# Complex-state attention: value rows of four heads made once with their bias, and spread on lanes by products with a 0/1 pattern of 32 rows

## The chip, the cores and the metric

The kernel runs on one Trainium2 chip, on 8 cores at once, one batch element on each. The time is the device time in microseconds of the slowest core, for one execution of the whole program. Nothing passes between the cores.

## What is computed

An audio tower of four layers on a sequence of 367 frames with 128 features, per batch element. Only the first layer's attention is touched by the change. For normalised input `x` and 8 heads of width 32 it is, cut to what matters:

```
q = (x @ wq_w.T + wq_b).reshape(batch, length, H, 32)      # k and v alike
kv = einsum('blhi,blhj->blhij', k, v)
ph = phazor / abs(phazor) * exp(-abs(phazor))              # complex, one for each (head, i, j)
filt = ph ** t * phazor_init                               # t = 0 .. length - 1
conv = causal convolution over time of filt and kv
out_h = einsum('blhi,blhij->blhj', q, (conv + last_conv_init * ph ** (t + 1)).real)
out = out_h.reshape(batch, length, 256) @ wout_w.T + wout_b
```

So each head has 32 x 32 complex states, each driven by `k_i * v_j` with its own decay and turn per frame. Around this stand a tokenizer (a convolution over 9 taps and a squashing), an expert layer, a selective scan, a second expert layer, two more attentions, a wave feed-forward and a last expert layer, with a normalisation ahead of each.

## The kernel before

**Tiling.** The 1024 states of a head lie on 128 partitions ("lanes") by 8 tiles (`TILES`). A lane is a pair of one value index out of four and one key index out of 32; tile `t` holds the values 4t to 4t+3. In the last four tiles the two halves of the lanes are exchanged (`CROSSED`). Time runs along the free dimension, in 8 spans of 46 frames (`SPANS`, `SPAN`), and within a span the scan works on blocks of two frames. The loop has `steps` = 8 heads x 8 spans = 64 steps.

**The drive of the states.** `fill_k(h)` and `fill_q(h)` multiply the normalised input by weights that repeat the head's 32 keys on the four groups of lanes. ScalarE reads each with its bias into `k_rep`, `q_rep`. For the values, `lay_values` spreads the head's 32 columns of `wv` over the lanes: a weight of 128 x 128 for each tile, in `g.v_lanes` (two buffers). VectorE does this for heads 0 and 1 in the tokenizer, ScalarE for the others in `lay_v`. `fill_v(n)` (line 568) multiplies such a weight with the normalised input, and `make_u(n)` (line 913) on VectorE adds the bias `g.vbias` and multiplies by `k_rep`. There are 64 tiles of this kind, 8 ahead of the loop and the others in it, some ten tiles ahead of the step that reads them (`ahead`). The first 8 alternate between two PSUM banks, the later ones use one.

**A step.** GpSimd multiplies u by the drive table (`drive`, line 796), TensorE adds the pairs and exchanges halves with the identity in 64x64 pieces (`add_blocks`, line 580), VectorE scans (line 917), turns the states back (line 931), multiplies by q (line 956) what TensorE has added up (`add_parts`, line 596), makes one u (line 913) and carries the state into the next span (lines 940 and 945). GpSimd and ScalarE make the tables of the next heads in between. `sum_rows` (line 637) adds up over the keys.

**Values once more.** Terms of the same frame and of the frame before are computed apart. For them `fill_v_rep(group)` (line 604) makes the value rows of four heads as one product, the 128 columns of `wv` of that group, and `read_v_rep` on ScalarE adds a bias `g.v_rows_bias` by row into `v_rep`. `multiply_v` and `multiply_last_v` (lines 963 and 968) use them at the end of each group of four heads. The two row products stand in heads 0 and 4, at span 5.

**Order.** Each engine's program is written out by hand, with semaphores between them. All loads go through the SP queue in order: those of the tokenizer, then 14 for the attention (`phz_loaded`, among them three for `g.vbias`), then 11 small ones (`near_loaded`, the last eight of them `g.v_rows_bias`), then the exchange of the drive tables.

Of the kernel before, what the change touches and what calls it, by code (L numbers as in the profile page):

```python
# [15 lines left out]
ALU = mybir.AluOpType  # L16
# [23 lines left out]
STRIDE = 2  # L40
BLOCKS = SPAN // STRIDE
HEAD_GROUP = DIM // WIDTH
PHZ_LOADS, NEAR_LOADS = 14, 11
# [165 lines left out]
def tokenize(nc, g, early):  # L209
    lam = float(np.float32(1.0 / (1.0 + 1e-7)))  # L210
    eps = 1e-7
    with ExitStack() as ctx:
# [6 lines left out]
        scale, v, vn, th = (s.sb(n, [DIM, FRAMES]) for n in ("scale", "v", "vn", "th"))  # L219
        re_im, last = (s.sb(n, [DIM, 2, LANE_TILES]) for n in ("re_im", "last"))  # L220
# [91 lines left out]
        def _(dve):  # L312
# [57 lines left out]
            dve.wait_ge(g.phz_loaded, 16 * PHZ_LOADS)  # L370
            for h in range(2):
                lay_values(nc.vector.tensor_copy, g, g.v_lanes[h], h)
            dve.wait_ge(cleared, 4)
            norm.vector(dve)
# [69 lines left out]
def lay_values(copy, g, laid, h):  # L444

    own = g.wv[:, h * WIDTH:(h + 1) * WIDTH]
# [10 lines left out]
def phazor_attention(nc, g, later_loads):  # L457
# [37 lines left out]
    with ExitStack() as ctx:  # L495
# [13 lines left out]
        v_rep = s.sb("v_rep", [DIM, FRAMES])  # L509
        near_same = s.sb("near_same", [DIM, 2, FRAMES])  # L510
        near_last = s.sb("near_last", [DIM, 2, ODD])
        (pads_set, k_filled, k_read, q_filled, q_read, v_laid, v_filled, u_done, drive_done, decay_ready,
         scanned, carry_step, turned, z_ready, q_done, summed, out_copied, projected, table_step,
         levels_ready, odd_made, odd_ready, drives_made, added, paired, v_rep_filled, v_rep_read, near_step,
         same_done, same_summed, same_out, last_summed, last_out, drives_ready, crossed_even, crossed_odd) = (s.sem(n) for n in (
             "pads_set", "k_filled", "k_read", "q_filled", "q_read", "v_laid", "v_filled", "u_done", "drive_done",
             "decay_ready", "scanned", "carry_step", "turned", "z_ready", "q_done", "summed", "out_copied", "projected",
             "table_step", "levels_ready", "odd_made", "odd_ready", "drives_made", "added", "paired",
             "v_rep_filled", "v_rep_read", "near_step", "same_done", "same_summed", "same_out", "last_summed", "last_out",
             "drives_ready", "crossed_even", "crossed_odd"))  # L520
        crossed = (crossed_even, crossed_odd)
        block = g.chapter.block
# [19 lines left out]
        def _(pe):  # L542
            g.chapter.wait_for_stage_before(pe)

            def fill_k(h):
                if h < 2:
                    wait_from(pe, k_read, h)
                else:
                    pe.wait_ge(q_read, h - 1)
                    wait_from(pe, v_rep_read, (h + 1) // HEAD_GROUP)  # L550
                    wait_from(pe, last_out, (h - 2) // HEAD_GROUP)
# [3 lines left out]
            def fill_q(h):  # L555
                pe.wait_ge(k_read, min(h + 2, HEADS))
                wait_from(pe, q_read, h)
                wait_from(pe, v_rep_read, (h + 2) // HEAD_GROUP if h else 0)
# [4 lines left out]
            def fill_v(n):  # L563
                h, t = divmod(n, TILES)
                if t == 0:
                    wait_from(pe, v_laid, h - 1)
                wait_from(pe, u_done, n - 1 if n < TILES else n)
                nc.tensor.matmul(g.ps[:, v_bank(n), 0:FRAMES], g.v_lanes[h % 2][:, t, :], g.normed[:, 0:FRAMES],  # L568
# [32 lines left out]
            def fill_v_rep(group):  # L601

                pe.wait_ge(q_read, group * HEAD_GROUP + 2)
                nc.tensor.matmul(g.ps[:, KQ_BANK, 0:FRAMES], g.wv[:, group * DIM:(group + 1) * DIM], g.normed[:, 0:FRAMES],
                                 start=True, stop=True).then_inc(v_rep_filled, 1)
# [40 lines left out]
            half, three_quarters = SPANS // 2 * SPAN, SPANS * 3 // 4 * SPAN  # L646
            fill_k(0)
# [8 lines left out]
            for n in range(steps):  # L656
# [11 lines left out]
                if c == 5 and h % HEAD_GROUP == 0:  # L668
                    fill_v_rep(h // HEAD_GROUP)
# [28 lines left out]
        def _(act):  # L698

            def lay_v(h):  # L700

                act.wait_ge(v_filled, (h - 1) * TILES)
                lay_values(nc.scalar.copy, g, g.v_lanes[h % 2], h).then_inc(v_laid, 1)

# [20 lines left out]
            def read_v_rep(group):  # L725

                act.wait_ge(v_rep_filled, group + 1)
                act.wait_ge(g.near_loaded, 16 * NEAR_LOADS)
                wait_from(act, last_out, group)
                nc.scalar.activation(v_rep[:, :], g.ps[:, KQ_BANK, 0:FRAMES], ACT.Identity,  # L730
                                     bias=g.v_rows_bias[:, group:group + 1]).then_inc(v_rep_read, 1)
# [24 lines left out]
            for n in range(steps):  # L756
                h, c = divmod(n, SPANS)
                pair, at = divmod(n, 2 * SPANS)
                if c == 0 and h + 2 < HEADS:
                    lay_v(h + 2)  # L760
# [6 lines left out]
                if c == 5 and h % HEAD_GROUP == 0:  # L767
                    read_v_rep(h // HEAD_GROUP)
# [1675 lines left out]
```

## Time and profile before

| | us |
|---|---|
| median of 2 runs (lowest, highest) | 648.16 (647.1, 649.22) |
| the profiled execution | 646.7 |
| its span on the slowest core (core 3) | 644.9 |
| spans of the 8 cores | 638.6 to 644.9 |
| busy on core 3: TensorE, VectorE, ScalarE, GpSimd | 522.1, 466.2, 311.7, 261.8 |

The span runs from the first to the last instruction of a core; the execution's own time has the launch around it. Busy times overlap. A matmul in fp32 stands in the trace as two passes, so 64 tiles are 128 matmuls, and the ends of matmuls are modelled. The granted clock is a share of 2.4 GHz: 1.00 is the upper level, 0.50 the lower one of 1.2 GHz, and a figure between them is a mean over a stretch.

### The profile page before, as it was taken

Reading aid. Unit: us, or ns where it says so; the run is one execution under the profiler, and the core shown is the slowest. Engines: PE = TensorE matmul, PEld = TensorE weight load, DVE = VectorE, ACT = ScalarE, POOL = GpSimd, SP = SyncE. Lnnn points to the kernel's source line nnn. Section 1 sums busy time; section 2 is a strip of 40 time slices with the busy share of each in tenths; the row PEclk is TensorE's granted clock in tenths of the full one; section 3 lists DMA queues with packets and bytes.
Section 4 is the critical chain, followed back from the end, with each engine's and each line's share of the span. In section 5 each row is a group of like instructions: output and inputs, shape, how many; then the busy total and the mean of one; then the engine's idle time right before and its main releaser. Section 6 shows DMA issues by size and latency. Waiting matters only on the chain. (4 is left out here: it accounts for less than half of the span.)

```text
span 644.9 us, 11212 instructions; the slowest of 8 cores (638.6 to 644.9 us)
## 1 busy us (share of the span) xinstructions
PE 522.1 (81%) x4124; PEld 307.1 (48%) x4124; DVE 466.2 (72%) x887; ACT 311.7 (48%) x725; POOL 261.8 (41%) x291
## 2 busy tenths in 40 slices
PE   6869979899999778981776789998997477779993
PEld 3635445455544445550333346887544111167782
DVE  6768999999999975739999973786524999333111
ACT  4461965745740004256556533541143899944540
POOL 4997899988875622008566621110300000000000
PEclk9989999999999999996899999998869555578996
DMA  6104000000010007700000000000420000000000
GB/s 135 29 1 129 17 14 14 6 22 2 1 25 2 2 2 202 216 1 0 1 0 1 1 1 1 2 0 2 164 99 1 1 1 2 0 0 1 1 1 12
DMA packets 12968, 17.89 MB, mean 28 GB/s; under 512 B 6417, under 2 KB 11506, under 8 KB 12146
## 3 DMA queue, kind: packets, MB, share of 16 engines
q1 hardware_dynamic: 12914, 17.18, 9.5%
q8 instruction: 33, 0.54, 0.4%
q14 instruction: 21, 0.17, 0.1%
HBM read 15.48 MB, written 0.19 MB: 24 GB/s over the span
## 5 line engine op out<-in xcount | busy, mean ns | idle before, releaser
L796 POOL TENSOR_TENSOR phz_driven<-phz_u,phz_drive 128x736 f32<-128x736 f32 x64 | 103.5, 1621 | 24.2 <-PE ps L580 21.8
L596 PE MATMUL ps<-phz_back,ident 64*64 64x184 f32 x1024 | 54.9, 328 | 15.1 <-DVE phz_z L956 14.8
L917 DVE TENSOR_TENSOR_SCAN ps<-phz_decays,ps 128x400 f32<-128x400 f32 x64 | 63.7, 995 | 2.6
L580 PE MATMUL ps<-phz_driven,ident 64*64 64x184 f32 x1024 | 57.6, 338 | 9.6 <-POOL phz_driven L796 7.1
L1349 POOL TENSOR_TENSOR ssm_h<-ssm_u,ssm_b_lane 128x734 f32<-128x734 f32 x31 | 50.5, 1631 | 25.8 <-DVE ssm_hc L1416 19.2
L2015 PE MATMUL ps<-wave_wav,wave_pick 128*32 128x367 f32 x256 | 42.8, 819 | 22.5 <-ACT wave_wav L2037 22.5
L931 DVE TENSOR_TENSOR phz_back<-ps,phz_turn 128x736 f32<-128x736 f32 x64 | 59.2, 924 | 2.2
L568 PE MATMUL ps<-normed,phz_v_lanes 128*128 128x367 f32 x128 | 56.2, 526 | 3.2 <-DVE phz_u L913 3.1
L580 PEld LDWEIGHTS ps<-phz_driven,ident 64*64 64x64 f32 x1024 | 34.4, 134 | 45.1 <-POOL phz_driven L796 22.0
L196 ACT ACTIVATE phz_prod<-phz_turn,phz_starts 128x46 f32<-128x46 f32 x224 | 52.2, 332 | 6.1 <-POOL phz_turn L133 6.1
L1427 DVE TENSOR_TENSOR_SCAN ssm_h<-ps,ssm_h 128x734 f32<-128x734 f32 x32 | 53.5, 1676 | 0.8 <-POOL ssm_h L1349 0.8
L596 PEld LDWEIGHTS ps<-phz_back,ident 64*64 64x64 f32 x1024 | 36.0, 133 | 31.3 <-DVE phz_back L931 23.0
L1514 PEld LDWEIGHTS ps<-moe_w,moe_hid 128*128 128x128 f32 x384 | 45.1, 192 | 3.3
L1271 PE MATMUL ps<-ssm_hc,ident 128*128 128x367 f32 x128 | 46.0, 483 | 0.0
L1514 PE MATMUL ps<-moe_w,moe_hid 128*128 128x128 f32 x384 | 45.1, 275 | 0.0
L2122 POOL MEMSET win_mask<- 128x256 f32 x1 | 0.3, 311 | 109.0 <-DVE hidden L2097 109.0
L1504 PE MATMUL ps<-normed,moe_w 128*128 128x367 f32 x128 | 42.6, 476 | 0.5 <-DVE normed L440 0.5
L1559 ACT ACTIVATE moe_hid<-ps,moe_b 128x367 f32<-128x367 f32 x64 | 33.6, 564 | 19.2 <-PE ps L1504 18.2
L913 DVE SCALAR_TENSOR_TENSOR phz_u<-ps,phz_vb,phz_k_rep 128x367 f32<-128x367 f32 x64 | 37.8, 592 | 5.6 <-PE ps L568 5.3
L2015 PEld LDWEIGHTS ps<-wave_wav,wave_pick 128*32 128x32 f32 x256 | 9.6, 159 | 54.6 <-ACT wave_wav L2037 32.2
L1253 PE MATMUL ps<-ssm_bc_parts,ssm_pick_bf 96*128 96x367 bf16 x32 | 10.6, 332 | 29.0 <-DVE ssm_hc L1416 25.3
L956 DVE TENSOR_TENSOR phz_z<-ps,phz_q_rep 128x368 f32<-128x368 f32 x64 | 33.9, 530 | 0.0
(436 smaller groups left out, 1015.4 us busy)
## 6 DMA issues: line engine op xcount, KB each, us to landing
moe_w<-in_moe_w SPq DMA_DIRECT2D x4, 2048.0 KB
moe_w<-in_moe_w SPq DMA_DIRECT2D x2, 1024.0 KB, 6.3
phz_drive<-phz_drive SPq DMA_DIRECT2D x16, 92.0 KB, 2.3
phz_wk<-in_wk_w SPq DMA_DIRECT2D x1, 512.0 KB
phz_wq<-in_wq_w SPq DMA_DIRECT2D x1, 512.0 KB
moe_gamma<-in_moe_gamma SPq DMA_DIRECT2D x1, 512.0 KB
moe_b<-in_moe_b SPq DMA_DIRECT2D x1, 512.0 KB
tok_w<-in_tok_kernel SPq DMA_DIRECT2D x1, 256.0 KB, 3.6
```

Source lines behind the costliest of these rows:

```text
L196: ins = self.nc.scalar.activation(self.in_block(self.prod[c], p)[:, :, tile, :], self.in_block(self.turn, p)[:, :, tile, :], ACT.Copy, sca ...
L568: nc.tensor.matmul(g.ps[:, v_bank(n), 0:FRAMES], g.v_lanes[h % 2][:, t, :], g.normed[:, 0:FRAMES], start=True, stop=True).then_inc(v_fille ...
L580: ins = nc.tensor.matmul(rows_of_blocks()[to * HALF:(to + 1) * HALF, x, :, :, TERMS:].rearrange("p a k c -> p k a c"), g.ident[rows, rows] ...
L596: ins = nc.tensor.matmul(out[to * HALF:(to + 1) * HALF, :].rearrange("p (a c) -> p a c", c=SPAN), g.ident[rows, rows], back[n % 2][rows, x ...
L796: nc.gpsimd.tensor_tensor(driven[n % 2][:, :, :, :], u[h % 2][:, :, c * SPAN:(c + 1) * SPAN].unsqueeze(1).broadcast_to(shape), g.drive_tab ...
L917: nc.vector.tensor_tensor_scan(g.ps[:, STATE_BANK, 0:2 * SCANNED], decays[n // SPANS % 2][:, :, :, :].rearrange("p t k c -> p (t k c)"), b ...
L931: tt(back[n % 2][:, :, :, :, :].rearrange("p x a k (m q) -> p (x a) k m q", q=STRIDE), blocks, turns, ALU.mult).then_inc(turned, 1)
L1271: ins = nc.tensor.matmul(g.ps[:, Y_BANKS[k], 0:FRAMES], g.ident[:, :], hc[st % RING][:, k, :], start=(st == 0), stop=(st == states - 1))
L1349: nc.gpsimd.tensor_tensor(h[st % 4][:, :, :], u[:, :, :], b_lane[st % RING][:, :].unsqueeze(1).broadcast_to([DIM, parts, FRAMES]), ALU.mul ...
L1427: nc.vector.tensor_tensor_scan(flat, d_a[st % sides], flat, 0.0, ALU.mult, ALU.add).then_inc(scanned, 1)
L1514: ins = nc.tensor.matmul(out, hid[e % 2][:, k, c * DIM:(c + 1) * DIM], w.w2[:, e, k, :], start=(k == 0), stop=(k == inner - 1))
L2015: ins = nc.tensor.matmul(g.ps[group * rows:(group + 1) * rows, SUM_BANK, 0:FRAMES], g.wave_pick[:, part, n * rows:(n + 1) * rows], wav[b % ...
```

## The change

The value rows of four heads are made once as a product, now for both uses: `fill_rows(0)` at the start of the stage, `fill_rows(1)` at span 5 of head 1. The bias is added when they are read out of PSUM into `v_rows[group]`, by VectorE for the first group and by ScalarE for the second. `fill_v` then no longer multiplies the normalised input by a spread weight; it multiplies the 32 rows of its head in `v_rows` by a fixed pattern of zeros and ones, `g.lane_pick`, which repeats each value on its 32 lanes. The pattern is the same for each head and is laid once in the tokenizer, from sums over the identity. With the bias already in the rows, `make_u` becomes a product of two operands. The spread weights, their layout on VectorE and ScalarE, `g.vbias` and its three loads are gone. VectorE's wait for the attention's loads in the tokenizer is gone; TensorE waits for them at the start of the stage, and VectorE waits there for the small loads and for the first rows.

```diff
@@ -40,7 +40,7 @@
-PHZ_LOADS, NEAR_LOADS = 14, 11
+PHZ_LOADS, NEAR_LOADS = 11, 11
@@ -217,6 +217,7 @@
+        own_row = s.sb("own_row", [DIM, WIDTH])
@@ -367,10 +368,9 @@
-            dve.wait_ge(g.phz_loaded, 16 * PHZ_LOADS)
-            for h in range(2):
-                lay_values(nc.vector.tensor_copy, g, g.v_lanes[h], h)
...
+            done(nc.vector.tensor_reduce(own_row[:, :], g.ident[:, :].rearrange("p (h j) -> p j h", j=WIDTH), AX_X, ALU.add))
+            lay_on_lanes(nc.vector.tensor_copy, g.lane_pick, own_row)
@@ -441,9 +441,8 @@
-def lay_values(copy, g, laid, h):
-    own = g.wv[:, h * WIDTH:(h + 1) * WIDTH]
+def lay_on_lanes(copy, laid, own):
@@ -506,19 +505,20 @@
-        v_rep = s.sb("v_rep", [DIM, FRAMES])
+        v_rows = [s.sb(f"v_rows{group}", [DIM, FRAMES]) for group in range(2)]
...
-        (pads_set, k_filled, k_read, q_filled, q_read, v_laid, v_filled, u_done, drive_done, decay_ready,
+        (pads_set, k_filled, k_read, q_filled, q_read, rows_filled, rows_read, late_rows_read, v_filled, u_done, drive_done, decay_ready,
...
-         levels_ready, odd_made, odd_ready, drives_made, added, paired, v_rep_filled, v_rep_read, near_step,
+         levels_ready, odd_made, odd_ready, drives_made, added, paired, near_step,
...
-             "pads_set", "k_filled", "k_read", "q_filled", "q_read", "v_laid", "v_filled", "u_done", "drive_done",
+             "pads_set", "k_filled", "k_read", "q_filled", "q_read", "rows_filled", "rows_read", "late_rows_read", "v_filled", "u_done", "drive_done",
...
-             "v_rep_filled", "v_rep_read", "near_step", "same_done", "same_summed", "same_out", "last_summed", "last_out",
+             "near_step", "same_done", "same_summed", "same_out", "last_summed", "last_out",
...
+        rows_ready = (rows_read, late_rows_read)
@@ -547,7 +547,7 @@
-                    wait_from(pe, v_rep_read, (h + 1) // HEAD_GROUP)
+                    pe.wait_ge(rows_ready[0 if h < HEAD_GROUP else 1], 1)
@@ -555,17 +555,20 @@
-                wait_from(pe, v_rep_read, (h + 2) // HEAD_GROUP if h else 0)
+                if h:
+                    pe.wait_ge(rows_ready[0 if h < HEAD_GROUP - 1 else 1], 1)
...
+                group, k = divmod(h, HEAD_GROUP)
+                rows = slice(k * WIDTH, (k + 1) * WIDTH)
...
-                    wait_from(pe, v_laid, h - 1)
+                    pe.wait_ge(rows_ready[group], 1)
...
-                nc.tensor.matmul(g.ps[:, v_bank(n), 0:FRAMES], g.v_lanes[h % 2][:, t, :], g.normed[:, 0:FRAMES],
+                nc.tensor.matmul(g.ps[:, v_bank(n), 0:FRAMES], g.lane_pick[rows, t, :], v_rows[group][rows, :],
@@ -598,11 +601,12 @@
-            def fill_v_rep(group):
-                pe.wait_ge(q_read, group * HEAD_GROUP + 2)
+            def fill_rows(group):
+                if group:
+                    pe.wait_ge(q_read, 3)
...
-                                 start=True, stop=True).then_inc(v_rep_filled, 1)
+                                 start=True, stop=True).then_inc(rows_filled, 1)
@@ -644,6 +648,8 @@
+            pe.wait_ge(g.phz_loaded, 16 * PHZ_LOADS)
+            fill_rows(0)
@@ -665,8 +671,8 @@
-                if c == 5 and h % HEAD_GROUP == 0:
-                    fill_v_rep(h // HEAD_GROUP)
+                if c == 5 and h == 1:
+                    fill_rows(1)
@@ -697,11 +703,6 @@
-            def lay_v(h):
-                act.wait_ge(v_filled, (h - 1) * TILES)
-                lay_values(nc.scalar.copy, g, g.v_lanes[h % 2], h).then_inc(v_laid, 1)
@@ -722,13 +723,11 @@
-            def read_v_rep(group):
-                act.wait_ge(v_rep_filled, group + 1)
-                act.wait_ge(g.near_loaded, 16 * NEAR_LOADS)
-                wait_from(act, last_out, group)
-                nc.scalar.activation(v_rep[:, :], g.ps[:, KQ_BANK, 0:FRAMES], ACT.Identity,
-                                     bias=g.v_rows_bias[:, group:group + 1]).then_inc(v_rep_read, 1)
+            def read_late_rows():
+                act.wait_ge(rows_filled, 2)
+                nc.scalar.activation(v_rows[1][:, :], g.ps[:, KQ_BANK, 0:FRAMES], ACT.Identity, bias=g.v_rows_bias[:, 1:2]
+                                     ).then_inc(late_rows_read, 1)
@@ -756,16 +755,14 @@
-                if c == 0 and h + 2 < HEADS:
-                    lay_v(h + 2)
...
-                if c == 5 and h % HEAD_GROUP == 0:
-                    read_v_rep(h // HEAD_GROUP)
+                if c == 5 and h == 1:
+                    read_late_rows()
@@ -910,8 +907,7 @@
-                stt(u[h % 2][:, t, 0:FRAMES], g.ps[:, v_bank(n), 0:FRAMES], g.vbias[:, n:n + 1],
-                    k_rep[h % 2][:, :], ALU.add, ALU.mult).then_inc(u_done, 1)
+                tt(u[h % 2][:, t, 0:FRAMES], g.ps[:, v_bank(n), 0:FRAMES], k_rep[h % 2][:, :], ALU.mult).then_inc(u_done, 1)
@@ -960,13 +956,18 @@
-                tt(near_same[:, group, :], g.ps[:, KQ_BANK, 0:FRAMES], v_rep[:, :], ALU.mult).then_inc(same_out, 1)
+                dve.wait_ge(rows_ready[group], 1)
+                tt(near_same[:, group, :], g.ps[:, KQ_BANK, 0:FRAMES], v_rows[group][:, :], ALU.mult).then_inc(same_out, 1)
...
-                tt(near_last[:, group, :], g.ps[:, KQ_BANK, 0:ODD], v_rep[:, 0:FRAMES - 1:STRIDE], ALU.mult).then_inc(last_out, 1)
+                tt(near_last[:, group, :], g.ps[:, KQ_BANK, 0:ODD], v_rows[group][:, 0:FRAMES - 1:STRIDE], ALU.mult).then_inc(last_out, 1)
+            dve.wait_ge(g.near_loaded, 16 * NEAR_LOADS)
+            dve.wait_ge(rows_filled, 1)
+            nc.vector.tensor_scalar(v_rows[0][:, :], g.ps[:, KQ_BANK, 0:FRAMES], g.v_rows_bias[:, 0:1], None, ALU.add
+                                    ).then_inc(rows_read, 1)
@@ -2253,19 +2254,15 @@
-            g.kbias, g.qbias, g.vbias = sb1("phz_kb", [DIM, HEADS]), sb1("phz_qb", [DIM, HEADS]), sb1("phz_vb", [DIM, LANE_TILES])
+            g.kbias, g.qbias = sb1("phz_kb", [DIM, HEADS]), sb1("phz_qb", [DIM, HEADS])
...
-            g.v_lanes = [sb1(f"phz_v_lanes{p}", [DIM, TILES, DIM]) for p in range(2)]
+            g.lane_pick = sb1("phz_lane_pick", [DIM, TILES, DIM])
...
-            of_v, on_lanes = (bias.rearrange("p (h x t) -> p h x t", x=2, t=TILES // 2) for bias in (g.d["wv_b"], g.vbias[:, :]))
-            v_bias = [(on_lanes[:, :, DIRECT, :], of_v[:, :, DIRECT, :]),
-                      (on_lanes[0:half, :, CROSSED, :], of_v[half:DIM, :, CROSSED, :]),
-                      (on_lanes[half:DIM, :, CROSSED, :], of_v[0:half, :, CROSSED, :])]
@@ -2276,7 +2273,7 @@
-                     + [(dst, src, g.phz_loaded) for dst, src in v_bias] + [(dst, src, g.near_loaded) for dst, src in near])
+                     + [(dst, src, g.near_loaded) for dst, src in near])
```

## Rows read from the trace of the kernel before

**Rows 1.** Busy time in stretches: stretch, length, each engine's busy us (instructions), clock, DMA.
```profile
80.00:100.00 20.00, 16.15 (x219) 9.11 (x216) 18.63 (x31) 10.81 (x44) 18.85 (x21) 1.00 0.05 12
...
200.00:220.00 20.00, 16.20 (x257) 9.24 (x251) 19.46 (x33) 0.57 (x1) 12.84 (x9) 1.00 0.01 2
220.00:240.00 20.00, 14.94 (x282) 8.46 (x274) 17.05 (x29) 0.04 (x1) 6.46 (x4) 1.00 0.01 2
```
**Rows 2.** Waits of VectorE from 60 to 216 us: total us, times, longest.
```profile
DVE ps L940 <- PE ps L580: 0.8, 3, 0.3
```
**Rows 3.** Timeline of VectorE within one step: start, duration, instruction.
```profile
98.27 0.53 DVE L956 TENSOR_TENSOR phz_z<-ps,phz_q_rep 128x368 f32<-128x368 f32 x1
...
98.72 0.59 DVE L913 SCALAR_TENSOR_TENSOR phz_u<-ps,phz_vb,phz_k_rep 128x367 f32<-128x367 f32 x1
...
99.22 0.20 DVE L940 TENSOR_TENSOR ps<-ps,phz_carry 128x32 f32<-128x32 f32 x1
```
**Rows 4.** VectorE's groups by form: count, busy us, mean ns, idle before.
```profile
L913 DVE SCALAR_TENSOR_TENSOR phz_u<-ps,phz_vb,phz_k_rep 128x367 f32<-128x367 f32 x64 | 37.8, 592 | 5.6 <-PE ps L568 5.3 <-issue 0.3
...
L1381 DVE TENSOR_SCALAR ssm_u<-ps,ssm_cols 128x367 f32<-128x367 f32 x2 | 1.2, 656 | 4.6 <-ACT ssm_small L1307 4.6
...
L963 DVE TENSOR_TENSOR phz_near_same<-ps,phz_v_rep 128x367 f32<-128x367 f32 x2 | 1.1, 532 | 0.0
...
L1369 DVE TENSOR_SCALAR ssm_uc<-ssm_u,ssm_conv_w,ssm_cols 128x367 f32<-128x367 f32 x1 | 0.5, 470 | 1.3 <-ACT ssm_u L1296 1.3
```
**Rows 5.** Timeline, begin of heads 0 and 1: two rows of core 0, two of core 4.
```profile
34.43 0.20 DVE L945 COPY ps<-phz_first_terms 128x32 f32<-128x32 f32 x1 [3.18 <-PE ps L580]
...
65.61 0.18 DVE L945 COPY ps<-phz_first_terms 128x32 f32<-128x32 f32 x1
...
34.44 0.20 DVE L945 COPY ps<-phz_first_terms 128x32 f32<-128x32 f32 x1 [3.21 <-PE ps L580]
...
63.49 0.18 DVE L945 COPY ps<-phz_first_terms 128x32 f32<-128x32 f32 x1
```
**Rows 6.** Timeline of the start of the attention on core 3.
```profile
25.09 0.89 PE L552 MATMUL ps<-normed,phz_wk 128*128 128x367 f32 x2 [0.18 <-DVE normed L440]
...
26.74 1.11 DVE L913 SCALAR_TENSOR_TENSOR phz_u<-ps,phz_vb,phz_k_rep 128x367 f32<-128x367 f32 x2 [1.52 <-PE ps L568]
...
31.47 1.22 DVE L913 SCALAR_TENSOR_TENSOR phz_u<-ps,phz_vb,phz_k_rep 128x367 f32<-128x367 f32 x2 [0.36 <-PE ps L568]
...
33.20 1.62 POOL L796 TENSOR_TENSOR phz_driven<-phz_u,phz_drive 128x736 f32<-128x736 f32 x1
```
**Rows 7.** Timeline of TensorE in head 4, span 5, on core 3.
```profile
161.81 0.89 PE L568 MATMUL ps<-normed,phz_v_lanes 128*128 128x367 f32 x2
162.53 0.78 PE L604 MATMUL ps<-normed,phz_wv 128*128 128x367 f32 x2
```
**Rows 8.** Timeline of GpSimd on core 7, the first drive product.
```profile
35.79 1.61 POOL L796 TENSOR_TENSOR phz_driven<-phz_u,phz_drive 128x736 f32<-128x736 f32 x1 [1.11 <-DVE phz_u L913]
```
**Rows 9.** Timeline of the tokenizer's end on core 3: SP, VectorE, ScalarE.
```profile
16.10 4.84 SPq L111 DMA_DIRECT2D phz_v_rows_bias<-in_wv_b  x8
...
20.83 1.14 DVE L452 COPY phz_v_lanes<-phz_wv 128x256 f32<-128x256 f32 x2
...
21.62 0.46 ACT L425 ACTIVATE tok_ln_squares<-ps 128x367 f32<-128x367 f32 x1
```
**Rows 10.** The view of the tile of the eight small bias loads.
```profile
DMA to landing us min/median/max: 1.9/1.9/2.5
```
**Rows 11.** Timeline of TensorE: one row of core 5, one of core 7.
```profile
3.83 1.58 PE L273 MATMUL ps<-tok_sq,ones 64*128 64x375 f32 x2 [3.83 <-ACT tok_sq L295]
...
27.05 1.57 PE L552 MATMUL ps<-normed,phz_wk 128*128 128x367 f32 x2
```
**Rows 12.** TensorE's busy time in the wave stage: stretch, length, busy, clock, DMA.
```profile
530.00:535.00 5.00, 4.09 (x28) 0.50 0.00 0
```
**Rows 13.** TensorE's busy time on core 0 in its first head.
```profile
36.00:47.00 11.00, 9.57 (x70) 0.53 0.00 0
```

## The prediction

> **What bounds the kernel now.** I first read the busy time of each engine in stretches of 20 us, to see which engine has no room in the stage that the diff touches. The complex-state attention fills roughly 25 to 241 us. In the eight stretches from 60 to 220 us VectorE is busy between 18.6 and 19.6 of 20 us; the least and the last of them stand in [rows 1]. GpSimd comes next (18.85 in the stretch from 80 to 100), TensorE at a granted clock of 1.00 reaches 16 to 19, and its figure counts pipelined ends. Then I asked what VectorE waited for between 60 and 216 us. The longest answer is 0.8 us in all, for the pairing products of line 580 [rows 2]. So from the second head on VectorE's queue is the bound: a nanosecond taken off it shortens the stage, until GpSimd or TensorE is late instead, and work taken off the others shortens nothing.
>
> The timeline of one step shows VectorE with instructions nearly end to end, and there the price of an instruction is not its listed duration but the distance from its start to the next start, because the tails overlap. The product with q starts at 98.27, the making of u (line 913) at 98.72, the carry at 99.22 [rows 3]: 0.45 us for the one, 0.50 us for the other. Both read 128 rows by 367 or 368 columns, one operand from PSUM and one from SBUF. The only difference is that line 913 has three operands (it adds the bias), the other two.
>
> **The making of u.** The bias leaves line 913, so the 64 three-operand instructions become two-operand ones. By form, line 913 averages 592 ns, and line 963, a plain product of a PSUM bank and an SBUF tile at the same 128x367, averages 532 ns [rows 4]. That is 0.060 us by durations and 0.05 us by starts [rows 3]; I take 0.05, since starts are what the queue pays. Eight of the 64 are made ahead of the loop, ten in the eight steps of the first head (steps 0 to 2 make five, steps 3 to 7 five), and 46 in steps 8 to 53. Those 46 lie where VectorE is the bound: 46 x 0.05 = **-2.3 us**. In the first head the engines still wait for each other: on two cores that begin it within 0.01 us it lasts 31.2 and 29.1 us [rows 5]. The ten makes there are worth between nothing and 10 x 0.06 = 0.6; I take -0.2.
>
> **The start of the stage.** Before, TensorE made k of head 0 and then the first v tile from the normalised input. On the core shown, line 552 starts at 25.09 and the first u at 26.74, 1.65 us later [rows 6]. Now a chain stands there: the product for the value rows (0.89 us, the span of line 552), VectorE's addition of the bias out of PSUM, then the first spreading product, 0.89 us as the present line 568 [rows 7]. No row has the addition itself. A VectorE operation with a scalar operand at 128x367 takes 470 ns from SBUF and 656 ns from PSUM in two stages of arithmetic [rows 4]; I take 0.5, nearer to the first, since it has one stage. With three hand-overs of about 0.05 us the first u comes 0.89 + 0.5 + 0.89 + 0.15 = 2.43 us after the start, 0.8 later than now. The product for k and its reading on ScalarE run beside that chain and are ready earlier. The eight makes alternate between two banks, a chain of three rounds and a tail, so five of the shorter instructions give back 5 x 0.05 = 0.25. The last u is about 0.5 us later.
>
> What waits for that u is GpSimd's first drive product. On the core shown it starts at 33.20 with no wait noted, straight behind GpSimd's own table work, while the last pair of makes ends at 31.47 + 1.22 = 32.69 [rows 6]: 0.5 us of cover, so nothing is lost. On another core the same instruction waited 1.11 us for u [rows 8], and there the whole 0.5 shows; where the clock is at its lower level in these microseconds the two products lengthen and it may be 1.3. Cores two microseconds apart compete for slowest, so I take **+0.3**, bounds 0 and 1.3.
>
> **The added waits.** VectorE now waits ahead of the addition for the eleven near loads, with all eight makes queued behind it. The eight small bias loads are the last of them. Their issues run from 16.10 to 20.94 on the SP queue [rows 9], and a landing takes at most 2.5 us [rows 10], so they are there by 23.4, against 26.0 when the rows product is out. Three issues ahead of them on that queue are removed, which makes it earlier still. If that cover were gone, each microsecond of lateness would be a microsecond of start. TensorE's wait for the other loads moves to the same place; their last issue precedes the eight small ones. VectorE no longer waits for these loads in the tokenizer.
>
> **What is removed elsewhere.** In the tokenizer VectorE loses six layout copies, of which the last pair ends at 20.83 + 1.14 = 21.97, and gets one small reduction of the identity and three copies. ScalarE's square of the centred input ends at 21.62 + 0.46 = 22.08 [rows 9], and the normalisation goes on from that. So the copies were covered, by 0.11 us; a reduction plus half the copies fits in, and the gain is nothing. ScalarE loses its layout copies for heads 2 to 7 and one of two bias readings in the loop; it isn't late anywhere VectorE waits [rows 2], so nothing there either. The second rows product moves from head 4 to head 1, the same instruction on TensorE.
>
> **The spreading products.** They read 32 rows instead of 128 against a weight of 32x128. The columns that stream are the same 367. A product with 64 rows and 375 columns took 1.58 us for its two passes on one core, where a slow 128-row product with 367 columns took 1.57 us on another [rows 11]: the height made no difference. No row shows 32 rows at full width, and I keep the 0.89 us of line 568. TensorE has room in a step, so the bounds (a quarter of it, or a tenth more) change nothing.
>
> **The sum.** -2.3 - 0.2 + 0.3 = -2.2 us. The profiled execution took 646.7 us with a span of 644.9; it would take 644.5. The median of the runs shown is 648.16, 1.5 above the profiled one, and they lie 1.06 to either side of it: 648.16 - 2.2 = **646.0 us**.
>
> **Rivals.** First, *another engine takes over and nothing is gained*. GpSimd is at 18.85 of 20 in one stretch [rows 1], so a step that is 0.05 shorter asks 1.6% more of it, which is still under the full 20; but where its table work bunches, the wait moves from VectorE's queue to the drive product. Then the makes give nothing and the start costs 0.3: 648.5 us. For it: the first head's length. Against it: VectorE's 0.8 us of waiting in 156 us.
>
> Second, *the switch of array shape costs overlap*. Two products of the same form start 0.72 us apart (161.81 and 162.53), while one alone lasts 0.89 [rows 7]: 0.17 us of overlap. In the loop six k products, seven q products and one rows product follow directly on a spreading product, and would lose that overlap if the array had to run empty between 32 and 128 rows: 14 x 0.17 = 2.4 us if nothing covers it, which cancels the gain: 648.4 us. Against it: VectorE seldom waits for TensorE. The Trainium skill, TensorEngine Tiling (Array Packing), section Key Properties, speaks for it: changing the tiling mode drains TensorE, and 32-row products are a mode of their own. No row here shows the pair 32 and 128 rows; by that rule the time would be the rival's, by the waits in the rows it would be the forecast's.
>
> Third, on the slower side, *the narrow products don't hold TensorE's clock*. In the wave stage, products of 128x32 kept TensorE busy for 4.09 of 5 us and the granted clock stayed at 0.50, the 1.2 GHz level [rows 12]; in the last steps of the attention, with no v products and only 64x64 and narrower ones, it stayed at 1.00 [rows 1]. A third of the stage's streaming changes to 32 rows. The price: core 0 was granted 0.53 over the 11 us from 36 to 47 us [rows 13], so some 10 of them at half clock, and its first head took 31.2 against 29.1 us on core 4 [rows 5]: 0.2 us lost for each microsecond at half clock. Over the 160 us from 60 to 220 that would be +32: 680 us with the start. It passes 2% (13 us) once half clock lasts 65 us more than now; one or two spells more would be +2 to +4. Against it: the clock came back on core 0 with the stage still running, and the 64x64 products alone held it.
>
> **How the numbers follow.** The forecast has 0.60, nothing gained 0.18, the switch 0.12, the clock 0.10 (0.07 of that beyond 65 us). The lower end takes the full duration difference on all makes, 64 x 0.06 = 3.8, and the runs' spread of 1.06: 643.3. The upper end takes no gain, a start of 1.3, the switches at 2.4 and the same spread: 652.9. So 643 to 653, which leaves out the long clock fall and little else. Faster by over 2% has 0.02, since no term sums to 13 us. 2% is about what a measurement of this kernel can tell from no change. Slower by over 2% is the long fall, 0.07; within, 0.91.
>
> **What would show it.** Line 913's successor should stand as a two-operand product at 128x367 with a mean near 532 ns and 0.45 us from its start to the next. VectorE should still be busy over 18.5 of 20 us from 60 to 220, and the scans of later heads should begin about 0.4 us earlier for each head that has passed. The first u should start 2.4 us after TensorE's first product of the stage, with no wait for a DMA ahead of the bias addition. Waits of the drive product or of the carry that grow by over 2 us would speak for the first two rivals, and a granted clock under 0.9 in a stretch between 60 and 220 for the third. I am wrong if the spreading products themselves take longer than 0.89 us, or if VectorE's two-operand product out of PSUM is slower here than on line 963.

## The result and the profile after

The change made the kernel slower: 654.45 us, the median of 11 runs, beside 649.13 us of 10 runs of the kernel before on the same chip. The ratio is 1.0083 with a 95% interval from 1.0065 to 1.0102. That is within 2%, yet the interval lies clear of 1. Some executions of a program on all cores fall into a slower state, in which one die shows a lower clock, so here and below the medians are of all executions and the ratios of those without that state alone. The profiled execution took 654.52 us with a span of 652.7, that is 7.8 above the profiled one of before in span; the medians say 5.3, as the profiled execution of before lies 2.4 below its median.

All rows below are of core 4 unless another is named, since the rows of before have its first head at full clock [rows 5]. First the busy time of TensorE in stretches of the changed kernel (stretch, length, busy us and instructions, granted clock, DMA share, GB/s):

```profile
28.00:32.00 4.00, 3.90 (x11) 0.93 0.22 47
32.00:36.00 4.00, 4.00 (x7) 0.50 0.01 2
36.00:60.00 24.00, 22.02 (x126) 0.50 0.00 1
60.00:64.00 4.00, 4.00 (x38) 0.50 0.00 0
64.00:68.00 4.00, 4.00 (x44) 0.79 0.67 180
...
100.00:200.00 100.00, 90.86 (x1190) 1.00 0.05 10
```

The same view of the kernel before, over the same microseconds, which the rows ahead of the prediction show only for core 0 [rows 13]:

```profile
32.00:64.00 32.00, 24.53 (x301) 1.00 0.26 74
```

From 28 to 32 us TensorE was granted 0.93, nearly all of it at the 2.4 GHz level. The eight spreading products of 32 rows had begun, with no product of another shape between them; from 32 to 36 us it was busy with them for 4.00 of 4.00 us, and the granted clock was 0.50, the 1.2 GHz level. It stayed there until past 64 us, and from 68 us on it was 1.00. By the same view every one of the eight cores was granted 0.50 from 35 to 42 us; in the kernel before, over these microseconds, five cores were granted 1.00 and the others 0.99, 0.76 and 0.58. The stage's start, in the timeline of the changed kernel (start, duration, engine, line, instruction, idle before); lines 608, 571, 969, 793 and 941 are the rows product, the spreading products, the bias addition, the drive product and the begin of a head:

```profile
25.43 0.54 DVE L440 TENSOR_TENSOR normed<-normed,ps 128x367 f32<-128x367 f32 x1 [1.87 <-PE ps L415]
26.04 1.57 PE L608 MATMUL ps<-normed,phz_wv 128*128 128x367 f32 x2
27.76 0.60 DVE L969 TENSOR_SCALAR phz_v_rows<-ps,phz_v_rows_bias 128x367 f32<-128x367 f32 x1 [1.60 <-PE ps L608]
28.48 8.35 PE L571 MATMUL ps<-phz_v_rows,phz_lane_pick 32*128 32x367 f32 x16
...
37.48 1.60 POOL L793 TENSOR_TENSOR phz_driven<-phz_u,phz_drive 128x736 f32<-128x736 f32 x1 [2.89 <-DVE phz_u L910]
42.17 0.19 DVE L941 COPY ps<-phz_first_terms 128x32 f32<-128x32 f32 x1 [4.76 <-PE ps L583]
...
76.80 0.18 DVE L941 COPY ps<-phz_first_terms 128x32 f32<-128x32 f32 x1
...
224.24 0.18 DVE L941 COPY ps<-phz_first_terms 128x32 f32<-128x32 f32 x1
```

The first head begins at 42.17 instead of 34.44 and the second at 76.80 instead of 63.49 [rows 5]: 13.3 us later, of which 2.4 had been lost ahead of the stage (the normalised input starts to be written at 25.43; it is 23.04 on this core of before and 26.44 on core 7 of before, so that spread isn't the change's). What waited was the drive product, 2.89 us for u, and the first head's begin, 4.76 us for the pairing products instead of 3.21 [rows 5]: the stage's start hangs on TensorE.

The later heads give a little back. From the begin of head 1 to that of head 7 it is 76.80 to 224.24, 147.44 us. Before it was 63.49 [rows 5] to this row:

```profile
211.73 0.18 DVE L945 COPY ps<-phz_first_terms 128x32 f32<-128x32 f32 x1
```

148.24 us, so six heads gained 0.80 us. As means of the eight cores, from the normalised input to the begin of head 0 it is 15.76 us instead of 11.57, head 0 takes 33.36 instead of 29.88, heads 1 to 6 take 147.39 instead of 148.28, and what follows the begin of head 7 differs by 0.4. So the loss lies in the start and in head 0. VectorE's queue is as full as it was [rows 1, 2]. Busy time of each engine (TensorE, weight loads, VectorE, ScalarE, GpSimd) in one stretch, then the longest of VectorE's waits from 77 to 224 us (in all, times, longest):

```profile
200.00:220.00 20.00, 18.16 (x254) 9.78 (x254) 19.50 (x35) 0.57 (x1) 13.45 (x10) 1.00 0.04 9
```

```profile
DVE ps L936 <- PE ps L583: 1.0, 3, 0.4
```

and the makes have the length that was forecast from the plain product [rows 4]; the groups by form (count, busy us, mean ns, idle before):

```profile
L571 PE MATMUL ps<-phz_v_rows,phz_lane_pick 32*128 32x367 f32 x128 | 62.2, 576 | 1.4 <-DVE phz_u L910 1.3
...
L910 DVE TENSOR_TENSOR phz_u<-ps,phz_k_rep 128x367 f32<-128x367 f32 x64 | 34.0, 531 | 8.6 <-PE ps L571 8.0 <-issue 0.3
```

### The profile page after: what moved, and what is told of

Read it like the earlier page. It is cut to its first block and busy times, and to the rows that moved or that the text cites. A ratio compares the mean times of both kernels' runs of the same rounds, so it can differ in the third digit from the quotient of the medians.

```text
span 652.7 us, 11193 instructions; the slowest of 8 cores (644.5 to 652.7 us)
## 1 busy us (share of the span) xinstructions
PE 534.2 (82%) x4124; PEld 310.8 (48%) x4124; DVE 463.7 (71%) x886; ACT 304.1 (47%) x706; POOL 261.7 (40%) x291
## 5 line engine op out<-in xcount | busy, mean ns | idle before, releaser
L583 PE MATMUL ps<-phz_driven,ident 64*64 64x184 f32 x1024 | 59.7, 348 | 7.1 <-POOL phz_driven L793 4.7
L571 PE MATMUL ps<-phz_v_rows,phz_lane_pick 32*128 32x367 f32 x128 | 62.2, 576 | 1.4 <-DVE phz_u L910 1.3
L599 PEld LDWEIGHTS ps<-phz_back,ident 64*64 64x64 f32 x1024 | 37.7, 138 | 28.8 <-DVE phz_back L927 23.4
L910 DVE TENSOR_TENSOR phz_u<-ps,phz_k_rep 128x367 f32<-128x367 f32 x64 | 34.0, 532 | 8.6 <-PE ps L571 8.1
L1254 PE MATMUL ps<-ssm_bc_parts,ssm_pick_bf 96*128 96x367 bf16 x32 | 10.6, 332 | 28.5 <-DVE ssm_hc L1417 24.8
```

The lines of the kernel that those rows point to most:

```text
L571: nc.tensor.matmul(g.ps[:, v_bank(n), 0:FRAMES], g.lane_pick[rows, t, :], v_rows[group][rows, :], start=True, stop=True).then_inc(v_filled, 1)
L583: ins = nc.tensor.matmul(rows_of_blocks()[to * HALF:(to + 1) * HALF, x, :, :, TERMS:].rearrange("p a k c -> p k a c"), g.ident[rows, rows] ...
L599: ins = nc.tensor.matmul(out[to * HALF:(to + 1) * HALF, :].rearrange("p (a c) -> p a c", c=SPAN), g.ident[rows, rows], back[n % 2][rows, x ...
```

## The experiments

Theory 1: while the spreading products with 32 rows run in the start and in the first head, TensorE is granted its lower level, and everything that hangs on TensorE there takes longer. Theory 2: the height is beside the point; the clock falls because the start has a product, an addition and a wait more. Beside these stood a question of size: where the forecast gain of 2.3 us in the later heads had gone.

This table is worked out from the same view for all eight cores and from the begins of heads on core 4. "Clock" is the mean over the cores of the granted clock from 32 to 64 us, with the least and the greatest; "heads 1 to 6" is from the begin of head 1 to that of head 7.

| kernel | time against the kernel before, 95% | clock, 32 to 64 us | heads 1 to 6 |
|---|---|---|---|
| before | 1 | 0.94 (0.84 to 1.00) | 148.24 |
| changed | 1.0083 (1.0065 to 1.0102) | 0.58 (0.50 to 0.70) | 147.44 |
| x1_tall | 0.9961 (0.9930 to 0.9993) | 0.96 (0.95 to 1.00) | 146.95 |
| x2_before_narrow | 1.0142 (1.0114 to 1.0170) | 0.54 (0.50 to 0.76) | 150.47 |
| x3_before_plain_make | 0.9956 (0.9937 to 0.9976) | 0.95 (0.84 to 1.00) | 147.38 |
| x4_mixed | 1.0032 (1.0012 to 1.0052) | 0.85 (0.73 to 0.95) | 147.48 |
| y1_tall_picks | 0.9956 (0.9939 to 0.9973) | 0.95 (0.89 to 1.00) | 146.93 |
| y2_tall_two | 0.9966 (0.9943 to 0.9988) | 0.97 (0.95 to 1.00) | 147.39 |
| y3_half_height | 1.0002 (0.9985 to 1.0019) | 0.81 (0.68 to 0.89) | 147.48 |
| y4_narrow_two | 1.0118 (1.0100 to 1.0137) | 0.59 (0.50 to 0.74) | 147.06 |

**x1_tall: full height, without the choice of the head.**

```diff
-nc.tensor.matmul(..., g.lane_pick[rows, t, :], v_rows[group][rows, :],
+nc.tensor.matmul(..., g.lane_pick[:, t, :], v_rows[group][:, :],
```

> The changed kernel with its spreading products at full height: all 128 rows of the pattern and of the value rows instead of the head's 32. It leaves out the choice of the head, so each lane gets the sum of the four heads' values. Theory 1 (32-row products let TensorE's clock fall at the start): the granted clock over 26 to 66 us is like the kernel before's, head 0 takes 29 to 31 us, and the time is 646.5 to 649. Theory 2 (the clock falls because the start now has a product, an addition and a wait more): 653 to 656, granted clock near 0.5 over 32 to 60 us as in the changed kernel.

645.4 us, ratio 0.9961, a little below what theory 1 had been given (646.5 to 649), with the first head at 28.6 to 30.2 us on the eight cores. The same rows as above, of this kernel, first TensorE's stretch and then the timeline:

```profile
32.00:64.00 32.00, 24.10 (x299) 1.00 0.26 74
```

```profile
22.91 0.54 DVE L440 TENSOR_TENSOR normed<-normed,ps 128x367 f32<-128x367 f32 x1 [1.03 <-PE ps L415]
23.50 0.89 PE L608 MATMUL ps<-normed,phz_wv 128*128 128x367 f32 x2 [0.18 <-DVE normed L440]
25.18 6.12 PE L571 MATMUL ps<-phz_v_rows,phz_lane_pick 128*128 128x367 f32 x16 [0.18 <-DVE phz_v_rows L969]
26.17 1.09 DVE L910 TENSOR_TENSOR phz_u<-ps,phz_k_rep 128x367 f32<-128x367 f32 x2 [1.05 <-PE ps L571]
31.95 1.61 POOL L793 TENSOR_TENSOR phz_driven<-phz_u,phz_drive 128x736 f32<-128x736 f32 x1 [0.33 <-DVE phz_u L910]
34.63 0.19 DVE L941 COPY ps<-phz_first_terms 128x32 f32<-128x32 f32 x1 [2.76 <-PE ps L583]
...
63.24 0.18 DVE L941 COPY ps<-phz_first_terms 128x32 f32<-128x32 f32 x1
...
210.19 0.18 DVE L941 COPY ps<-phz_first_terms 128x32 f32<-128x32 f32 x1
```

The chain of the start is all there, rows product, addition and wait, and the clock holds. Theory 2 falls. On every core of x1_tall the granted clock is 1.00 from 29 to 41 us, where the eight products and the first steps run. From the normalised input to the begin of head 0 it is 11.72 us here and 16.74 in the changed kernel; head 0 lasts 28.61 us here and 34.63 there.

Not all of the first difference is the height's. On core 4 of the changed kernel the rows product ahead of the 32-row products already ran at the lower level, 1.57 us at 26.04, as the first product does on core 7 of before [rows 11]. Core 0 of x1_tall starts like that, and its clock holds through the start:

```profile
25.49 0.54 DVE L440 TENSOR_TENSOR normed<-normed,ps 128x367 f32<-128x367 f32 x1 [1.87 <-PE ps L415]
26.10 1.57 PE L608 MATMUL ps<-normed,phz_wv 128*128 128x367 f32 x2
...
28.47 6.12 PE L571 MATMUL ps<-phz_v_rows,phz_lane_pick 128*128 128x367 f32 x16
...
37.93 0.19 DVE L941 COPY ps<-phz_first_terms 128x32 f32<-128x32 f32 x1 [2.76 <-PE ps L583]
```

Its start takes 12.44 us. So of the 5.02 us between 16.74 and 11.72, 0.72 go with the clock that the core brought along, and 4.30 with the height.

**x2_before_narrow: the height alone.**

```diff
+rows = slice(h % HEAD_GROUP * WIDTH, (h % HEAD_GROUP + 1) * WIDTH)
-nc.tensor.matmul(..., g.v_lanes[h % 2][:, t, :], g.normed[:, 0:FRAMES],
+nc.tensor.matmul(..., g.v_lanes[h % 2][rows, t, :], g.normed[rows, 0:FRAMES],
```

> The kernel before with its value products cut to 32 rows of the weights and of the normalised input (it leaves out three quarters of the sum over input channels); start, makes with bias and layings as before. Theory 1: 652 to 656, granted clock near 0.5 over most of 32 to 60 us. Theory 2: 648 to 650, clock as before.

657.77 us, ratio 1.0142: theory 1, and more than it had been given (656 at most). TensorE's stretches show why:

```profile
32.00:64.00 32.00, 29.83 (x157) 0.50 0.00 1
...
100.00:104.00 4.00, 4.00 (x42) 0.55 0.01 2
104.00:108.00 4.00, 4.00 (x38) 0.50 0.00 0
108.00:112.00 4.00, 4.00 (x54) 0.67 0.15 35
```

Beside the long fall there is a second one at the end of head 1 and the begin of head 2, and these two take 26.8 and 25.9 us. So a later head can lose the clock too. The changed kernel has no such fall: all eight cores are granted 1.00 from 72 to 238 us. What makes that difference wasn't found.

**x3_before_plain_make: the makes alone.**

```diff
-stt(u..., g.ps..., g.vbias[:, n:n + 1], k_rep[h % 2][:, :], ALU.add, ALU.mult)
+tt(u..., g.ps..., k_rep[h % 2][:, :], ALU.mult)
```

> The kernel before with the two-operand makes alone: the values' bias is left out of u, everything else stays. If VectorE's makes lie on the path in steps 8 to 53, as the prediction had it: 46 x 0.05 = 2.3 us less, 646.0 to 647.3, and a head in 24.45 us. If another engine sets the end of a step: heads in 24.7 to 24.8 us, 0.5 to 1 us less, 648 to 649.

645.28 us, ratio 0.9956. By the trace a head takes 24.72, 24.56, 24.35 and 24.23 us in heads 2 to 5 where it took 24.85, 24.84, 24.66 and 24.53: 0.13 to 0.31 less. Neither expectation fits: a head was given 24.45, or 24.7 to 24.8 us, and the heads run from the one figure to below the other; the time lies below both ranges. The ratio is worth 1.6 to 4.1 us, while heads 1 to 6 give 148.24 - 147.38 = 0.86. The clock over 32 to 64 us differs little, and the rest stays open, as does a head 1 that is 0.33 us longer than before on this core and about as much on the others.

**x4_mixed: head 0 as before, the others as changed.**

```diff
+if t == 0 and h:
...
+pick, values = (g.lane_pick[rows, t, :], v_rows[group][rows, :]) if h else (g.first_lanes[:, t, :], g.normed[:, 0:FRAMES])
...
-fill_rows(0)
 fill_k(0)
 for n in range(TILES):
     fill_v(n)
+fill_rows(0)
```

> Head 0 as in the kernel before (values by 128-row products of weights laid for it, makes with bias), heads 1 to 7 as in the changed kernel; the value rows of group 0 are made after head 0's makes, the pattern in a gap of the normalisation. If the loss lies in the start alone (either theory): 647 to 649, clock at the start as before, later heads in 24.70 us. If 32-row products cost clock or time in later heads as well: 650 to 654.

651.28 us, ratio 1.0032, in the range given to a loss in later heads too. The later heads lose nothing (147.48 beside 147.44 in the changed kernel), so the loss is ahead of them. The stage begins with 128-row products, but those for head 1, of 32 rows, are issued while head 0 runs, and on some cores the clock fell there. On core 2, this kernel's slowest (648.1 us, the other seven 641.3 to 643.6), the two stretches and the begins of heads 0 and 1 are:

```profile
24.00:32.00 8.00, 7.39 (x16) 0.56 0.11 24
32.00:64.00 32.00, 27.72 (x208) 0.73 0.05 14
```

```profile
38.50 0.20 DVE L951 COPY ps<-phz_first_terms 128x32 f32<-128x32 f32 x1 [2.40 <-PE ps L589]
...
72.74 0.18 DVE L951 COPY ps<-phz_first_terms 128x32 f32<-128x32 f32 x1
```

34.24 us for head 0, as in the changed kernel. The 0.56 of the first stretch isn't the fall in question: this core was at the lower level from 21 us on, ahead of the stage and of any 32-row product, and rose at 31. "The start" of theory 1 therefore has to include the first head, in which the products of head 1 run; that these are what lowered the clock is argued from x1_tall and y2_tall_two, which have the same chain at full height, and not shown by a run that changes head 1 alone.

**y2_tall_two and y4_narrow_two: the place.**

```diff
-rows = slice(k * WIDTH, (k + 1) * WIDTH)
+rows = slice(k * WIDTH, (k + 1) * WIDTH) if h >= 2 else slice(0, DIM)   # y2_tall_two
+rows = slice(k * WIDTH, (k + 1) * WIDTH) if h < 2 else slice(0, DIM)    # y4_narrow_two
```

> The changed kernel with the spreading products of heads 0 and 1 at full height (these two get the sum of four heads' values), those of heads 2 to 7 with 32 rows as they are. Theory 1 with the loss in the start alone: granted clock over 26 to 66 us as in the kernel before, 1.00 from 70 us on, later heads in 24.7, 24.75, 24.5, 24.4 us, the time 0.996 to 1.001 of the kernel before's. If 32-row products lower the clock in any head: stretches below 1.00 after 70 us, 1.003 or more.

> The counterpart of tall_two: 32-row spreading products in heads 0 and 1, full height in heads 2 to 7 (sum of four heads' values there). Loss in the start alone: 1.005 to 1.010, head 0 in 31 to 35 us, later heads in 24.55, 24.35, 24.25 us as with full height. If the start were not the place: 0.996 to 1.000.

646.13 us (0.9966) and 656.03 us (1.0118, above its expectation). The first has the clock of the kernel before over 32 to 64 us and 1.00 from 72 to 240 us on all cores; the second the clock of the changed kernel. With full height in heads 0 and 1, 32 rows in the other six cost no clock.

**y3_half_height: 64 rows.**

```diff
-rows = slice(k * WIDTH, (k + 1) * WIDTH)
+rows = slice(k // 2 * DIM // 2, (k // 2 + 1) * DIM // 2)
```

> The changed kernel with 64 rows in its spreading products (each lane gets the sum of two heads' values). If the loss follows the height step by step: between the changed kernel's 1.008 and the 128-row 0.996, about 1.002, with the clock at 0.5 for some 15 us of 24 to 72. If 64 rows do as 128: 0.996 to 0.998. If any height below 128 does as 32: 1.006 to 1.010.

648.81 us, ratio 1.0002, nearest to the first of the three, though 1.002 lies just outside the interval. TensorE's stretch stands between those of the others:

```profile
32.00:64.00 32.00, 28.00 (x236) 0.73 0.12 37
```

**Where the later heads' gain went.** One step of head 4 in the changed kernel, whose TensorE fills k of head 6 behind a spreading product (lines 552 and 583 are the k product and the pairing; PEld is the load of weights; 936 is the carry):

```profile
158.19 0.20 DVE L936 TENSOR_TENSOR ps<-ps,phz_carry 128x32 f32<-128x32 f32 x1
...
158.76 0.88 PE L571 MATMUL ps<-phz_v_rows,phz_lane_pick 32*128 32x367 f32 x2
...
159.57 0.30 PEld L552 LDWEIGHTS ps<-normed,phz_wk 128*128 128x128 f32 x2 [0.52 <-issue]
159.57 0.89 PE L552 MATMUL ps<-normed,phz_wk 128*128 128x367 f32 x2
...
160.38 0.88 PE L583 MATMUL ps<-phz_driven,ident 64*64 64x184 f32 x16
...
161.33 0.21 DVE L936 TENSOR_TENSOR ps<-ps,phz_carry 128x32 f32<-128x32 f32 x1
```

and the same step of x1_tall:

```profile
144.42 0.20 DVE L936 TENSOR_TENSOR ps<-ps,phz_carry 128x32 f32<-128x32 f32 x1
...
144.98 0.88 PE L571 MATMUL ps<-phz_v_rows,phz_lane_pick 128*128 128x367 f32 x2
...
145.40 0.50 PEld L552 LDWEIGHTS ps<-normed,phz_wk 128*128 128x128 f32 x2
...
145.71 0.78 PE L552 MATMUL ps<-normed,phz_wk 128*128 128x367 f32 x2
...
146.41 0.89 PE L583 MATMUL ps<-phz_driven,ident 64*64 64x184 f32 x16
...
147.42 0.21 DVE L936 TENSOR_TENSOR ps<-ps,phz_carry 128x32 f32<-128x32 f32 x1
```

At one height the weights of the k product are loaded while the spreading product still runs (145.40, beside 144.98 + 0.88); at two heights they are loaded only when the k product starts (159.57). From the spreading product to the pairing it is 1.62 us instead of 1.43, the carry waits, and the step takes 3.14 us instead of 3.00 (the carries' starts). That is the second rival. Most steps are free of it, 3.00 us in both kernels beside 3.06 before; by heads the changed kernel is 0, 0.21, 0.11, 0.16 and 0.01 us longer than x1_tall in heads 2 to 6. y2_tall_two, with 32 rows from head 2 on, has the changed kernel's heads (147.39 in all), y4_narrow_two nearly those of x1_tall (147.06).

**y1_tall_picks: a version that beats both.**

```diff
+def lay_pick(copy, g, h):
+    row = h % HEAD_GROUP * WIDTH
+    return lay_on_lanes(copy, g.lane_picks[h % PICKS], g.ident[:, row:row + WIDTH])
...
-nc.tensor.matmul(..., g.lane_pick[rows, t, :], v_rows[group][rows, :],
+nc.tensor.matmul(..., g.lane_picks[h % PICKS][:, t, :], v_rows[group][:, :],
...
+if c == 0 and h + 2 < HEADS:
+    wait_from(act, v_filled, (h + 3 - PICKS) * TILES)
+    lay_pick(nc.scalar.copy, g, h + 2).then_inc(pick_laid, 1)
```

> The whole computation: value rows and two-operand makes as in the changed kernel, but each head has a pattern of all 128 rows, zero outside its own 32, and its spreading product runs at full height. Three patterns in turn; the first two laid by VectorE in the tokenizer, six by ScalarE as in the kernel before. Theory 1a (the rows of the array in use set what happens to the clock): head 0 in 28.6 to 30.2 us, the time 0.993 to 0.999 of the kernel before's. Theory 1b (the rows that carry values other than zero set it): granted clock near 0.5 over most of 32 to 60 us as in the changed kernel, 1.006 to 1.010.

645.35 us, ratio 0.9956: theory 1a. It computes the whole result, where x1_tall leaves out the choice of the head, so the clock there isn't owed to x1_tall's other values. Three quarters of the pattern's rows are zero here, and the clock is that of the kernel before; it is the rows of the array in use, not the rows with a value, that go with it. TensorE's stretch and the begins of heads 0, 1 and 7:

```profile
32.00:64.00 32.00, 24.85 (x284) 0.95 0.21 74
```

```profile
35.05 0.20 DVE L951 COPY ps<-phz_first_terms 128x32 f32<-128x32 f32 x1 [2.76 <-PE ps L590]
...
64.88 0.18 DVE L951 COPY ps<-phz_first_terms 128x32 f32<-128x32 f32 x1
...
211.81 0.18 DVE L951 COPY ps<-phz_first_terms 128x32 f32<-128x32 f32 x1
```

## Why the prediction was wrong

**The step that failed is that on the spreading products: "TensorE has room in a step, so the bounds (a quarter of it, or a tenth more) change nothing."** It judged the 32-row products by the later heads, where TensorE at 1.00 had room, and by their length at one clock. That length was right: a pair lasts 0.88 us at full clock (158.76), as the 128-row one [rows 7]. But in the start VectorE's makes, GpSimd's first drive product and the first head's begin all wait for TensorE, and there the products brought the clock with them. The eight tiles took 8.35 us instead of 6.12, and by the means of the eight cores the start lost 4.2 us and head 0 lost 3.5.

**The third rival named the mechanism, in the wrong place and too small.** It looked for half clock from 60 to 220 us, where the changed kernel has none after 72 us, and gave "one or two spells more" 2 to 4 us and a chance of 0.10 with the longer fall. Its argument against, that the clock came back on core 0 with the stage running [rows 13], was in fact the warning: this stretch already lost its clock on most cores before. By the table a core spends on average (1 - 0.58) x 2 x 32 = 27 us of 32 to 64 at the lower level, against 4. Its rate of 0.2 us per microsecond is near for head 0: on core 4 the granted clock from 42.2 to 76.8 us is 0.66, so 23.5 us at half clock, for 34.63 - 28.61 = 6.0 us, 0.26 each. In the start it is 0.40: core 4 was granted 0.60 over 16.74 us, core 0 of x1_tall 0.89 over 12.44, so 13.4 us at half clock instead of 2.7, for 4.30 us. From 32 to 36 us TensorE was busy for 4.00 of 4.00 us with 0.50 granted. The Trainium skill, TensorE: Matmul & The Clock Gate, Part 1: The HAM clock gate, has the clock follow how busy the engine has recently been. The rows differ, and they decide: over 32 to 64 us core 4 was busy for 30.02 us here and granted 0.50, in x1_tall for 24.10 us and granted 1.00.

**The start's own term held where the clock did.** +0.3 was forecast, a choice between 0 and 0.5; with the clock held it is 11.72 (x1_tall) against 11.40 before (23.04 to 34.44), +0.32 on core 4. The first u came 2.67 us after the rows product there, forecast 2.43; the addition has 0.60 us where 0.5 was taken. With the 32-row products it is +4.2 as the mean of the eight cores, outside its bound of 1.3, because that bound lengthened two products and not the eight behind them.

**The makes' term was right in kind and too large.** 46 x 0.05 = 2.3 was forecast; 0.06 us come off each step that VectorE ends. x1_tall, without the change of height, gains 148.24 - 146.95 = 1.29 us, the changed kernel 0.80. The forecast took all 46 steps for VectorE's. In head 1 three steps of 3.2 to 3.8 us end, before and after, with pairing products that waited for GpSimd's drive product, and that head gained 0.10; in heads 3 to 6 of x1_tall two steps each stand at 3.08 or 3.09 us, with the carry just behind the end of the pairing products (149.56 + 0.88 and 150.51 in head 4), so that TensorE ends them. That is the first rival in part. The second rival took the 0.49 between x1_tall and the changed kernel, of the 2.4 it was priced at, since only some of its 14 places hold up the carry. The Trainium skill, TensorEngine Tiling (Array Packing), Key Properties, has TensorE drained at a change of tiling mode, and the trace agrees as far as it shows: the weights' load no longer overlaps, 0.81 us from start to start instead of 0.73.

**The covers held.** VectorE waited for the rows product and not for a DMA ahead of its addition (1.60 us, line 608), ScalarE's lost copies gave nothing, as y1_tall_picks shows: it has six of them again and the same heads as x1_tall (146.93 and 146.95). The tokenizer's shorter copies gave 0.1 us at most (22.91 beside 23.04 for the normalised input). The first head's -0.2 came out at -0.44 where the clock held on both sides (28.61 in x1_tall, 29.05 before).

**What is left of the forecast.** Where the height stays at 128 rows the change does gain: y1_tall_picks has 0.9956, 2.9 us less (1.8 to 4.0), beside a forecast of 2.2. That they lie so near is in part luck. The terms as the rows of x1_tall show them, +0.32, -0.44 and -1.29, come to -1.4, which lies outside that interval, and where the rest comes from wasn't found.

## What to carry to other kernels

Here a product over 32 rows of the array takes as long as one over 128 (0.88 us at full clock); it saves nothing on TensorE, and can cost its clock. Where an operand is only a part of the rows, pad the pattern with zeros to full height and keep one shape through the loop. And judge a change at the stage's start apart from its steady part: the engine that has room in one may be what everything waits for in the other.

## What was not expected of the hardware

TensorE busy without a gap, by the trace, on 32-row products was granted 0.50, and with 64 rows 0.68 to 0.89 over 32 to 64 us, between those of 32 and 128 rows. Once it was at 1.00 in the later heads, where 32-row products alternate with 64x64 ones, it stayed there in the changed kernel; in x2_before_narrow it fell once more, at 100 us, after 1.00 from 68 on (core 4). What tells these two apart is open.
